# Reordering the head of an eight-core MoE and attention kernel, with blank products on TensorE

## The chip, the cores and the metric

The kernel runs on all eight cores of one Trainium2 chip, one launch, with no traffic between cores. Each core has TensorE (PE in the rows), VectorE (DVE), ScalarE (ACT), GpSimd (POOL) and SyncE (SP), which run their own instruction lists in order and meet only at semaphores. The metric is device time in microseconds (us) of the slowest core. A kernel is run several times and the median counts.

## The reference

Three steps on x of shape (4, 1024, 128), each with a residual:

```python
x = x + 0.5 * ffn(layernorm(x))
x = x + attention(layernorm(x))
x = x + 0.5 * ffn(layernorm(x))
```

`ffn` is a mixture of experts: h = x W_in + b_in; logits = h W_gate + b_gate over 8 experts; the two largest softmax values are kept and made to sum to 1; each expert computes relu(h W1 + b1) W2 + b2 with 512 hidden columns; the weighted sum goes through W_out. `attention` has 16 heads of 8 columns, causal, with the scores multiplied by a value that depends on the clipped distance (0 to 16).

## The kernel before, in words

Two cores share a batch. A core holds eight tiles of 128 tokens in `X`: its own four query tiles and the four that it needs for keys. The first FFN (n = 1) runs on all eight, in two chunks (c = 0, 1) of 512 tokens; attention and the second FFN (n = 2) give the four query tiles.

**Precision.** Products that matter are done in bf16 halves: a value v is split into hi = bf16(v) and lo = bf16(v - hi), and a product takes three matmuls, hi*hi, hi*lo and lo*hi. So nearly everything that TensorE reads is made twice: the hi half by ScalarE, the lo half by VectorE (or GpSimd).

**Head of the first FFN** (the part that the change touches most). SyncE issues all loads (L1490 to L1498): x of chunk 0, constants `k1`, first parameters `p1` (W_in, the gate, W_out and more), then W1 and W2 in four pieces of two experts each, x of chunk 1, and the attention parameters `p2`. VectorE normalises x (`dve_layer_norm`, L241: statistics, a reciprocal root by Newton steps, then `xn`, L270). TensorE transposes the four tiles (L294), ScalarE copies them out of PSUM (`xnT`, L550), TensorE multiplies by W_in in fp32 (`pe_ffn_hidden`, L425), VectorE adds the bias (`h32`, L639), ScalarE makes `t_hi` from `h32` (L555), VectorE `t_lo` (L645).

**Folding.** W_out is multiplied into each expert's W2 once: `pe_fold(e)` (L327) makes the product in PSUM, `act_fold` (L334) the hi half, `dve_fold` (L339) the lo half. The banks are 4 and 5 for experts 0 and 1, then 7 and 6 in turn (`fold_bank`, L317). The bias b2 is folded likewise (`pe_fold_bias`, L347, in bank 7; `dve_fold_bias`, L356, reads it out). A dictionary `reader` remembers who last reads a bank, and `wait_bank` (L236) makes TensorE wait for that reader.

**Order of TensorE in the first FFN** (`ffn_pe`, L439): transposes, hidden, fold 0, gate (`pe_ffn_gate`, L434), fold 1, fold of the bias. Then for each expert e: `up(c, e)` (12 matmuls of 512 columns, L480 to L482), `down` of the expert before (48 matmuls of 128 columns, L497 to L500), and in chunk 0 `pe_fold(e + 2)` (L527). ScalarE makes two results of each quarter of `up` (L604 and L607), VectorE the lo part (L711), the weighted add into `X` (L721) and, between those, small steps of the routing (`route_weights`, L667) or of a layer norm, handed out by `advance`. With chunk 0 and expert 0, VectorE first does the bias fold and nine steps of the routing, then `dve_fold(1)`, then the four lo parts.

**Hand-over to attention.** The keys and queries are projected (`attn_pe_project`, `attn_act_project`, `attn_dve_project`). `attention_dve` (L1459) normalises the second chunk, does the projections in BEHIND (6, 7, 8), then `attn_dve_input(1)` (`t_lo` of the second chunk, L916). The attention itself is a list of events computed ahead (`attention_events`): "B" is the score product of half a stage on TensorE (`pe_event`, L1198, banks 0 to 3), "R" its maximum on VectorE, "M" the combination of maxima, with GpSimd's part in `pool_event` (L1334 to L1341), "S" and "PV" the transposed scores, exponentials and values.

The helper that makes TensorE wait for a bank:

```python
def wait_bank(pe, b):
    if reader[b] is not None:
        pe.wait_ge(*reader[b])
```

Of the kernel before, what the change touches and what calls it, by code (L numbers as in the profile page):

```python
# [14 lines left out]
F32 = mybir.dt.float32  # L15
# [6 lines left out]
P = 128  # L22
# [28 lines left out]
def columns(*widths):  # L51
    at, out = 0, {}
    for name, n in widths:
# [5 lines left out]
K1, K1_ALL = columns(("ident", P), ("shift", 320), ("neg", P), ("qlo", 1), ("klo", 1), ("klo0", 1), ("qbias", 1),  # L59
                     ("kbias", 1), ("pad", 1), ("order", EXPERTS), ("head", 4))  # L60
P1, P1_ALL = columns(("w_in", P), ("w_gate", EXPERTS), ("b_in", 1), ("b_gate", EXPERTS), ("b1", EXPERTS * HT),
                     ("w_out", P), ("b2t", PAIR), ("b_out", P))
P2, P2_ALL = columns(("bo", P), ("rel", CLIP + 1), ("wv", P),
# [26 lines left out]
def build(nc, x, k1, p1, p2, w1, w2, out):  # L90
    ctx = ExitStack()
    with ctx:
# [90 lines left out]
        s_k1, s_p1, s_p2 = sem("constants_loaded"), sem("first_parameters_loaded"), sem("parameters_loaded")  # L183
        s_st1 = [sem(f"w1_staged{k}") for k in range(PIECES)]
# [4 lines left out]
        s_bf = sem("bf16_constants_ready")  # L189
# [49 lines left out]

# [63 lines left out]

        def act_w1_hi(act, k):
            act.wait_ge(s_st1[k], 16)
            act.activation(weights[:, 0, piece(k)], stage[:, 0, piece(k)], ACT.Identity).then_inc(s_hi, 1)

        def pool_w1_lo(pool, k):

            pool.wait_ge(s_hi, k + 1)
            for half in range(2):
                cols = slice(k * PIECE + half * PIECE // 2, k * PIECE + (half + 1) * PIECE // 2)
                ins = pool.tensor_tensor(weights[:, 1, cols], stage[:, 0, cols], weights[:, 0, cols], ALU.subtract)
            ins.then_inc(s_lo, 1)
# [4 lines left out]
        def pe_fold(pe, e):  # L320

            b = fold_bank(e)
            if e % EPP == 0:
                pe.wait_ge(s_st2[e // EPP], 16)
# [114 lines left out]
        def ffn_pe(pe, n):  # L439
# [65 lines left out]
            if n == 1:  # L505
                pe.wait_ge(s_k1, 16)
                pe.wait_ge(s_p1, 16)
                pe_ffn_transposes(pe, n, 0)
                pe_ffn_hidden(pe, n, 0)
                pe_fold(pe, 0)  # L510
                pe_ffn_gate(pe, n, 0)
                pe_fold(pe, 1)
                pe_fold_bias(pe)
            for c in range(CH):
                for e in range(EXPERTS):
                    up(c, e)
                    if e == ROUTE_AT[n, c]:
# [39 lines left out]

        def act_route_exp(act, n, c):
# [4 lines left out]
        def ffn_act(act, n):  # L563
# [7 lines left out]
            if n == 1:  # L571
                act.wait_ge(s_k1, 16)
                act.activation(ident_bf[:], ident, ACT.Identity)
# [1014 lines left out]
```

## Time and profile before

| what | us |
|---|---|
| median of 3 runs | 281.75 (281.12 to 282.04) |
| the profiled execution, its own time | 283.0 |
| its span on the slowest core (core 5) | 281.2 |
| spans of all eight cores | 275.8 to 281.2 |
| TensorE busy on core 5 | 250.8 |
| VectorE busy | 226.9 |
| ScalarE busy | 200.2 |
| GpSimd busy | 83.4 |

The profile is one execution on the slowest core, with times from the start of its span. Busy time of TensorE includes the pipeline of each matmul, so a busy TensorE need not be at its peak; starts of neighbouring matmuls tell its pace.
### The profile page before, as it was taken

The numbers are of one execution on the slowest core, as the hardware profiler recorded it, in microseconds if no ns is written. First come the engines' busy times: TensorE is split into PE (matmuls) and PEld (weight loads), VectorE is DVE, ScalarE is ACT, GpSimd is POOL, SyncE is SP. The second block draws the span as 40 slices with busy tenths as digits, with TensorE's granted clock in tenths as the row PEclk, the third lists the DMA queues.
The fourth block names the chain that finished last, engine by engine and source line by source line (L and its number), as shares of the span: only waits on it lengthen the run. The fifth ranks groups of instructions, "written<-read, shape, count | busy, mean of one in ns | idle before, by whom it ended". The sixth has DMA issues, their size and how long they took to land.

```text
span 281.2 us, 7639 instructions; the slowest of 8 cores (275.8 to 281.2 us)
## 1 busy us (share of the span) xinstructions
PE 250.8 (89%) x2973; PEld 188.8 (67%) x2973; DVE 226.9 (81%) x676; ACT 200.2 (71%) x376; POOL 83.4 (30%) x105
## 2 busy tenths in 40 slices
PE   0489999999999999997499978879999999999894
PEld 0174777767667766663287756746777769988794
DVE  3337899998789999997966788898878847977884
ACT  1328999978899898866566635445666789976980
POOL 6140303000006006345897933333334201400000
PEclk9999999999999999999869999997999999999999
DMA  6995000000000000000000000000000000000000
GB/s 129 192 378 181 3 3 0 2 0 2 3 0 2 3 0 2 0 3 0 0 2 3 3 0 3 2 0 2 3 2 0 2 3 2 2 1 2 21 0 21
DMA packets 3219, 6.94 MB, mean 25 GB/s; under 512 B 240, under 2 KB 1904, under 8 KB 3184
## 3 DMA queue, kind: packets, MB, share of 16 engines
q1 hardware_dynamic: 3184, 6.45, 8.4%
q8 instruction: 24, 0.39, 0.6%
q14 instruction: 11, 0.09, 0.1%
HBM read 6.19 MB, written 0.26 MB: 23 GB/s over the span
## 4 chain that ended last, share of the span: by engine, by line
PE 58%; DVE 24%; ACT 7%; issue 5%; DMA 4%; SPq 1%; DVEq 0%; ACTq 0%
PE PS L1272 7%; DVE mid_lo L711 6%; PE PS L480 5%; PE PS L1254 5%; PE PS L482 4%; PE PS L481 4%; DMA stage_km<-w 4%; PE PS L497 4%; PE PS L499 4%; PE PS L500 4%; PE PS L1257 4%; PE PS L327 3%; PE PS L1222 3%; ACT shared L604 3%; DVE X L721 3%
## 5 line engine op out<-in xcount | busy, mean ns | idle before, releaser
L604 ACT ACTIVATE shared<-PS,par 128x512 f32<-128x512 f32 (+1 forms) x128 | 72.6, 596 | 8.5 <-PE PS L482 6.3
L711 DVE TENSOR_TENSOR mid_lo<-shared,mid_hi 128x512 bf16<-128x512 f32 (+1 forms) x96 | 69.7, 732 | 11.0 <-ACT mid_hi L607 4.7
L1300 ACT ACTIVATE PT<-PS 128x512 f32<-128x512 f32 x80 | 45.2, 596 | 34.4 <-PE PS L1257 20.8
L497 PE MATMUL PS<-weights,mid_hi 128*128 128x128 bf16 x384 | 66.0, 219 | 0.8 <-DVE X L721 0.8
L500 PE MATMUL PS<-weights,mid_lo 128*128 128x128 bf16 x384 | 65.9, 219 | 0.0
L499 PE MATMUL PS<-weights,mid_hi 128*128 128x128 bf16 x384 | 65.9, 219 | 0.0
L607 ACT ACTIVATE mid_hi<-PS,par 128x512 bf16<-128x512 f32 x64 | 46.6, 728 | 0.0
L480 PE MATMUL PS<-t_hi,weights 128*128 128x512 bf16 (+1 forms) x128 | 42.2, 330 | 2.6 <-ACT shared L604 1.9
L481 PE MATMUL PS<-t_lo,weights 128*128 128x512 bf16 (+1 forms) x128 | 42.0, 328 | 0.0
L482 PE MATMUL PS<-t_hi,weights 128*128 128x512 bf16 (+1 forms) x128 | 42.0, 328 | 0.0
L497 PEld LDWEIGHTS PS<-weights,mid_hi 128*128 128x128 bf16 x384 | 37.6, 98 | 3.1 <-DVE X L721 1.0
L499 PEld LDWEIGHTS PS<-weights,mid_hi 128*128 128x128 bf16 x384 | 37.6, 98 | 1.8
L500 PEld LDWEIGHTS PS<-weights,mid_lo 128*128 128x128 bf16 x384 | 37.6, 98 | 0.0
L721 DVE SCALAR_TENSOR_TENSOR X<-PS,route,X 128x128 f32<-128x128 f32 x96 | 27.5, 341 | 1.0 <-PE PS L500 0.9
L1387 DVE CUSTOM_DVE_ANT_0 shared<-PS,A 128x256 f32<-128x256 f32 x64 | 24.3, 418 | 2.8 <-PE PS L1225 2.7
L1272 PE MATMUL PS<-PT,vaug 128*32 128x128 f32 x640 | 26.5, 285 | 0.0
L1005 POOL TENSOR_TENSOR stage_km<-Kfull,c 128x512 bf16<-128x512 bf16 x12 | 14.6, 1248 | 28.9 <-DVE Kfull L990 28.9
L1341 POOL TENSOR_TENSOR shared<-shared,nmr 128x1024 f32<-128x1024 f32 x12 | 22.7, 1892 | 0.9
L480 PEld LDWEIGHTS PS<-t_hi,weights 128*128 128x128 bf16 x128 | 12.6, 99 | 12.8 <-ACT shared L604 2.6
L1222 PE MATMUL PS<-stage_km,QF 128*128 128x256 bf16 (+1 forms) x64 | 19.6, 351 | 1.8 <-DVE mxp L1387 1.8
L1379 DVE TENSOR_REDUCE mxp<-PS 128x2 f32<-128x1024 f32 x16 | 19.2, 1220 | 1.0 <-PE PS L1222 0.7
L1219 PE MATMUL PS<-neg_bf,ident_bf 128*128 128x128 bf16 x64 | 13.6, 227 | 6.9 <-DVE mxp L1387 3.0
(165 smaller groups left out, 456.8 us busy)
## 6 DMA issues: line engine op xcount, KB each, us to landing
stage_km<-w SPq DMA_DIRECT2D x8, 512.0 KB, 13.5
par<-p SPq DMA_DIRECT2D x1, 904.5 KB, 12.8
X<-x SPq DMA_DIRECT2D x2, 256.0 KB, 8.3
c<-k SPq DMA_DIRECT2D x1, 297.0 KB, 5.7
out<-X SPq DMA_DIRECT2D x2, 128.0 KB, 1.9
par<-p SPq DMA_DIRECT2D x1, 236.5 KB, 6.1
```

The lines of the kernel that those rows point to most:

```text
L480: pe.matmul(bank[ht][:, 0:width], w_h, t_hi[:, cols], start=True, stop=False)
L481: pe.matmul(bank[ht][:, 0:width], w_h, t_lo[:, cols], start=False, stop=False)
L482: pe.matmul(bank[ht][:, 0:width], w_l, t_hi[:, cols], start=False, stop=True).then_inc(f["up_full"], 1)
L497: pe.matmul(o, m_h, w2_hi[:, e, ht, :], start=(ht == 0 and t == 0), stop=False, skip_group_check=True)
L499: pe.matmul(o, m_h, w2_lo[:, e, ht, :], start=False, stop=False, skip_group_check=True)
L500: ins = pe.matmul(o, m_l, w2_hi[:, e, ht, :], start=False, stop=(ht == HT - 1), skip_group_check=True)
L604: act.activation(units_of(n, c, q, ht, ht + 1)[:, 0, :], bank[ht][:, 0:width], ACT.Relu, bias=b1[:, HT * e + ht:HT * e + ht + 1]).then_inc ...
L607: act.activation(mid_of(mid_hi, n, q, ht, ht + 1)[:, 0, :], bank[ht][:, 0:width], ACT.Relu, bias=b1[:, HT * e + ht:HT * e + ht + 1]).then_ ...
L711: dve.tensor_tensor(lo, units, hi, ALU.subtract).then_inc(f["lo_dve"], 1)
L721: ins = dve.scalar_tensor_tensor(out=X[:, t0 + k, :], in0=bank[4 + e % 2][:, P * k:P * (k + 1)], scalar=route[:, t0 + k, e:e + 1], in1=X[: ...
L1272: ins = pe.matmul(bank[6][32 * j:32 * (j + 1), o], vaug[:, (1 - kt % 2) * QS + kt // 2, 4 * g + j, :], PT[:, i % RING, j, :], start=(kt == ...
L1300: act.activation(PT[:, i % RING, :, :], bank[4 + i % 2].rearrange("p (j q) -> p j q", j=4), ACT.Exp).then_inc(a["exp_done"], 1)
```

## The change

Seven things are done at once.

1. The columns of `k1` and `p1` are put in another order and each is loaded in two parts, the first part being what the head needs. W1 of the first two experts is loaded expert by expert. The loads are reordered: x(0), k1 first part, p1 first part, W1 of expert 0, p1 second part, W1 of expert 1, W2 piece 0, W1 and W2 piece 1, x(1), W1 and W2 piece 2, k1 second part, p2, W1 and W2 piece 3. Before, 11 loads were issued; now 16.
2. x comes, and the result leaves, in the layout of the SBUF tile: each partition's row is one run of 2048 bytes for a load of x, where before it was four of 512.
3. `t_hi` and `t_lo` of chunk 0 are made from PSUM directly, with the bias added in the same instruction; `h32`, which the gate alone then needs, comes after.
4. TensorE does `up(0, 0)` first, then the gate, fold 0, fold 1 and the bias fold. The lo half of W1 of expert 0 is made by VectorE, the others by GpSimd one expert at a time.
5. On VectorE, for expert 0, eight routing steps come first, then the lo parts with `dve_fold(0)` after the third, then `dve_fold(1)` and `dve_fold_bias`. On ScalarE, folds 0 and 1 come inside and behind the expert's parts, and the two bf16 constants are made at expert 3.
6. TensorE multiplies zeros into bank 3: 30 matmuls of 320 columns while x is loaded, and 3 behind the hidden product. Behind the score products of halves 1, 2 and 3 of attention it multiplies 5, 4 and 4 times 512 columns into bank 7, with the result unused.
7. In `attention_dve`, `attn_dve_input(1)` moves ahead of the last projection in BEHIND.

The diff, cut to its core:

```diff
+        BLANKS = (30, 3)
+        BLANKS_BEHIND = {1: 5, 2: 4, 3: 4}
+
+        def pe_blank(pe, times):
+
+            blank = route_pair[:].rearrange("p t e -> p (t e)")
+            for _ in range(times):
+                pe.matmul(bank[3][:, 0:TILES * PAIR], blank[:, 0:P], blank, start=True, stop=True)
...
+        def act_w1_hi_of(act, e):
+
+            act.wait_ge(s_st1_first if e == 0 else s_st1[0], 16)
+            act.activation(weights[:, 0, expert(e)], stage[:, 0, expert(e)], ACT.Identity).then_inc(s_hi, 1)
...
+        def dve_w1_lo_first(dve):
+            dve.wait_ge(s_hi, 1)
+            dve.tensor_tensor(weights[:, 1, expert(0)], stage[:, 0, expert(0)], weights[:, 0, expert(0)],
+                              ALU.subtract).then_inc(s_lo_first, 1)
+
+        def pool_w1_lo(pool, e):
+
+            pool.wait_ge(s_hi, e + 1 if e < EPP else (e // EPP + 1) * EPP)
+            pool.tensor_tensor(weights[:, 1, expert(e)], stage[:, 0, expert(e)], weights[:, 0, expert(e)],
+                               ALU.subtract).then_inc(s_lo, 1)
...
@@ pe_fold
+            if e == 0:
+                pe.wait_ge(s_fold_in, 16)
...
@@ up
-                if n == 1 and c == 0 and e % EPP == 0:
-                    pe.wait_ge(s_lo, e // EPP + 1)
+                if n == 1 and c == 0:
+                    if e == 0:
+                        pe.wait_ge(s_lo_first, 1)
+                    else:
+                        pe.wait_ge(s_lo, e)
...
@@ ffn_pe
             if n == 1:
+                pe.wait_ge(s_blank, 1)
+                pe_blank(pe, BLANKS[0])
                 pe.wait_ge(s_k1, 16)
                 pe.wait_ge(s_p1, 16)
                 pe_ffn_transposes(pe, n, 0)
                 pe_ffn_hidden(pe, n, 0)
-                pe_fold(pe, 0)
-                pe_ffn_gate(pe, n, 0)
-                pe_fold(pe, 1)
-                pe_fold_bias(pe)
+                pe_blank(pe, BLANKS[1])
             for c in range(CH):
                 for e in range(EXPERTS):
                     up(c, e)
+                    if (n, c, e) == (1, 0, 0):
+                        pe_ffn_gate(pe, n, 0)
+                        pe_fold(pe, 0)
+                        pe_fold(pe, 1)
+                        pe_fold_bias(pe)
...
@@ ffn_act
                 act_ffn_transposed(act, n, 0)
-                act_w1_hi(act, 0)
-                act_ffn_hidden_hi(act, n, 0)
-                act_fold(act, 0)
+                act_w1_hi_of(act, 0)
+                act_first_hidden_hi(act)
+                act_w1_hi_of(act, 1)
...
+                    if (n, c, e) == (1, 0, 3):
+                        act.wait_ge(s_k2, 16)
+                        act.activation(ident_bf[:], ident, ACT.Identity)
+                        act.activation(neg_bf[:], neg, ACT.Identity).then_inc(s_bf, 1)
...
+                        if (n, c, e, k) == (1, 0, 0, 2):
+                            act_fold(act, 0)
                     if (n, c, e) == (1, 0, 0):
+                        act_fold(act, 1)
+                        act_w1_hi(act, 1)
                         act_fold_bias(act)
...
@@ ffn_dve, parts
+                    if (n, c, e, k) == (1, 0, 0, 2):
+                        dve_fold(dve, 0)
...
@@ ffn_dve
                 finish(dve_layer_norm(dve, *CHUNKS[n][0], f["xn_ready"]))
+                dve_w1_lo_first(dve)
+                dve_first_hidden_lo(dve)
                 dve_ffn_hidden(dve, n, 0)
-                dve_ffn_hidden_lo(dve, n, 0)
                 dve_ffn_gate(dve, n, 0)
-                dve_fold(dve, 0)
...
                         if (c, e) == (0, 0):
                             pace = 1
-                            dve_fold_bias(dve)
-                            advance(small, STEPS_TO_EXP - 3)
+                            advance(small, STEPS_TO_EXP - 4)
...
-                    if n == 1 and c == 0 and e < EXPERTS - 1:
+                    if n == 1 and c == 0 and 0 < e < EXPERTS - 1:
                         dve_fold(dve, e + 1)
                     parts(c, e, small, pace)
                     if (n, c, e) == (1, 0, 0):
+                        dve_fold(dve, 1)
+                        dve_fold_bias(dve)
+                    if (n, c, e) == (1, 0, 1):
                         dve_fold_bias_lo(dve)
...
@@ pe_event, kind "B"
                 ins.then_inc(b_full[u], 1)
+                for k in range(BLANKS_BEHIND.get(i, 0)):
+                    if k == 0:
+                        wait_bank(pe, 7)
+                    pe.matmul(bank[7], ident_bf[:], t_hi[:, 0:CHUNK], start=True, stop=True)
...
@@ attention_dve
             for i in BEHIND:
+                if i == BEHIND[-1]:
+                    attn_dve_input(dve, 1)
                 attn_dve_project(dve, i)
-            attn_dve_input(dve, 1)
...
@@ SyncE
             load_x(0)
-            sp.dma_start(c1[:], k1).then_inc(s_k1, 16)
-            sp.dma_start(par1[:], p1).then_inc(s_p1, 16)
-            load_experts(0)
+            sp.dma_start(c1[:, 0:K1_FIRST], k1[:, 0:K1_FIRST]).then_inc(s_k1, 16)
+            sp.dma_start(par1[:, 0:P1_FIRST], p1[:, 0:P1_FIRST]).then_inc(s_p1, 16)
+            load_w1(expert(0), s_st1_first)
+            sp.dma_start(par1[:, P1_FIRST:P1_ALL], p1[:, P1_FIRST:P1_ALL]).then_inc(s_fold_in, 16)
+            load_w1(expert(1), s_st1[0])
+            load_w2(0)
...
-            pool.memset(route_pair[:], 0.0)
+            pool.memset(route_pair[:], 0.0).then_inc(s_blank, 1)
```

## Rows read from the trace of the kernel before

**Rows 1.** All cores: span and mean granted clock of cores 0 and 5.

```profile
core 0: 278.9 us, clock 0.994
core 5: 281.2 us, clock 0.982
```

**Rows 2.** Chain of waits of core 5, 0 to 60 us: start, us, what.

```profile
2.70 12.41 DMA stage_km<-w
...
21.76 0.43 PE PS L481
...
28.05 0.22 PE PS L482
30.94 0.95 PE PS L327 x8
31.89 0.21 PE PS L480
```

**Rows 3.** Timeline of core 5, the head: start, us, engine, line, what [idle before].

```profile
4.54 0.87 DVE L249 BATCH_NORM_STATS2 bn<-X 128x6 f32<-128x128 f32 x4 [4.54 <-DMA X<-x]
8.04 1.11 DVE L270 TENSOR_SCALAR xn<-X,mv,rstd 128x128 f32<-128x128 f32 x4
9.78 0.60 ACT L550 ACTIVATE xnT<-PS 128x512 f32<-128x512 f32 x1 [2.34 <-PE PS L294]
10.43 2.08 PE L425 MATMUL PS<-xnT,par 128*128 128x512 f32 x2 [0.75 <-ACT xnT L550]
13.33 0.63 ACT L555 ACTIVATE t_hi<-h 128x512 bf16<-128x512 f32 x1 [0.72 <-DVE h L639]
28.10 0.22 PE L497 MATMUL PS<-weights,mid_hi 128*128 128x128 bf16 x1
```

**Rows 4.** Timeline of core 2, its first VectorE instruction.

```profile
3.58 0.87 DVE L249 BATCH_NORM_STATS2 bn<-X 128x6 f32<-128x128 f32 x4 [3.58 <-DMA X<-x]
```

**Rows 5.** Timeline of core 5, TensorE at 57 and 63 us.

```profile
57.08 1.02 PE L425 MATMUL PS<-xnT,par 128*128 128x512 f32 x2
...
63.65 1.01 PE L434 MATMUL PS<-par,h 128*128 128x8 f32 x8
```

**Rows 6.** Timeline of core 5, VectorE from the gate to expert 0's first lo part.

```profile
18.77 0.19 DVE L651 TENSOR_TENSOR logits<-PS,par 128x32 f32<-128x32 f32 x1 [3.28 <-PE PS L434]
19.00 0.69 DVE L339 SCALAR_TENSOR_TENSOR weights<-PS,weights 128x512 bf16<-128x512 f32 x1
21.26 0.28 DVE L356 TENSOR_TENSOR b2o<-PS,par 40x128 f32<-40x128 f32 x1 [1.57 <-PE PS L347]
21.47 0.17 DVE L659 TENSOR_REDUCE top<-logits 128x4 f32<-128x32 f32 x1
...
23.24 0.19 DVE L661 TENSOR_TENSOR oh<-oh,c 128x32 f32<-128x32 f32 x1
...
23.95 0.69 DVE L711 TENSOR_TENSOR mid_lo<-shared,mid_hi 128x512 bf16<-128x512 f32 x1
24.56 0.18 DVE L662 TENSOR_REDUCE rt<-oh 128x4 f32<-128x32 f32 x1
```

**Rows 7.** Stretches of core 5: us, busy time of PE, PEld, DVE, ACT, POOL, PEclk, DMA.

```profile
34.00:60.00 26.00, 26.00 (x279) 19.83 (x278) 25.68 (x73) 23.53 (x41) 2.42 (x2) 1.00 0.01 2
...
134.00:138.80 4.80, 2.42 (x22) 1.59 (x22) 4.58 (x17) 3.12 (x6) 4.53 (x7) 1.00 0.00 0
138.80:142.20 3.40, 2.14 (x18) 1.78 (x17) 2.84 (x13) 0.60 (x2) 3.32 (x4) 0.50 0.00 0
142.20:145.60 3.40, 3.40 (x27) 2.83 (x29) 2.16 (x10) 3.10 (x6) 2.90 (x4) 0.50 0.02 5
```

**Rows 8.** Chain of waits of core 5, 105 to 150 us.

```profile
129.35 0.66 DVE QB L981
```

**Rows 9.** Timeline of GpSimd on core 5, the fifth stage's first step.

```profile
153.07 0.20 POOL L1334 CAST M<-nmax 128x4 bf16<-128x4 f32 x1 [1.40 <-DVE nmax L1397]
```

**Rows 10.** DMA issues: KB of each, median us from issue to landing.

```profile
out<-X SPq DMA_DIRECT2D x2, 128.0 KB, 1.9
```

More of the change, by code:

```diff
@@ L56, in columns @@
     return out, at
-K1, K1_ALL = columns(("ident", P), ("shift", 320), ("neg", P), ("qlo", 1), ("klo", 1), ("klo0", 1), ("qbias", 1),
-                     ("kbias", 1), ("pad", 1), ("order", EXPERTS), ("head", 4))
+K1, K1_ALL = columns(("ident", P), ("qlo", 1), ("klo", 1), ("klo0", 1), ("qbias", 1),
+                     ("kbias", 1), ("pad", 1), ("order", EXPERTS), ("head", 4), ("shift", 320), ("neg", P))
 P1, P1_ALL = columns(("w_in", P), ("w_gate", EXPERTS), ("b_in", 1), ("b_gate", EXPERTS), ("b1", EXPERTS * HT),
                      ("w_out", P), ("b2t", PAIR), ("b_out", P))
+K1_FIRST, P1_FIRST = K1["shift"].start, P1["w_out"].start
 P2, P2_ALL = columns(("bo", P), ("rel", CLIP + 1), ("wv", P),
@@ L303, in piece, with expert @@
             return slice(k * PIECE, (k + 1) * PIECE)
+        def expert(e):
+            return slice(e * HID, (e + 1) * HID)
+        def act_w1_hi_of(act, e):
+            act.wait_ge(s_st1_first if e == 0 else s_st1[0], 16)
+            act.activation(weights[:, 0, expert(e)], stage[:, 0, expert(e)], ACT.Identity).then_inc(s_hi, 1)
         def act_w1_hi(act, k):
             act.wait_ge(s_st1[k], 16)
[L307 to L315, printed above, removed]
+            act.activation(weights[:, 0, piece(k)], stage[:, 0, piece(k)], ACT.Identity).then_inc(s_hi, EPP)
+        def dve_w1_lo_first(dve):
[6 more added lines that the diff above has]
+                               ALU.subtract).then_inc(s_lo, 1)
         def fold_bank(e):
@@ L556, in act_ffn_hidden_hi, with act_first_hidden_hi @@
                            ACT.Identity).then_inc(F[n]["hi_ready"], 1)
+        def act_first_hidden_hi(act):
+            act.wait_ge(F[1]["h_full"], 1)
+            act.activation(t_hi[:, tokens_of(1, 0)], bank[INPUT_BANKS[1, 0][1]], ACT.Identity,
+                           bias=b_in).then_inc(F[1]["hi_ready"], 1)
         def act_route_exp(act, n, c):
@@ L646, in dve_ffn_hidden_lo, with dve_first_hidden_lo @@
                               ALU.subtract).then_inc(F[n]["lo_ready"], 1)
+        def dve_first_hidden_lo(dve):
+            dve.wait_ge(F[1]["hi_ready"], 1)
+            dve.scalar_tensor_tensor(out=t_lo[:, tokens_of(1, 0)], in0=bank[INPUT_BANKS[1, 0][1]], scalar=b_in,
+                                     in1=t_hi[:, tokens_of(1, 0)], op0=ALU.add,
+                                     op1=ALU.subtract).then_inc(F[1]["lo_ready"], 1)
         def dve_ffn_gate(dve, n, c):
@@ L819, in ffn_pool @@
             if n == 1:
-                for k in range(PIECES):
-                    pool_w1_lo(pool, k)
+                for e in range(1, EXPERTS):
+                    pool_w1_lo(pool, e)
                 for step in range(4):
@@ L1585 @@
         b, odd = divmod(core, 2)
-        out[b, odd::2] = r.results[core]["out_0"]
+        out[b, odd::2] = r.results[core]["out_0"].transpose(1, 0, 2)
     return out.reshape(BATCH, SEQ, P)
```

39 lines of the change are left out of this document (22 added, 17 removed).

## The prediction

> **What bounds the kernel now.** The spans of the cores come first: core 5 is the slowest, and core 0, whose mean clock was 0.994 and not 0.982, ended 2.3 us sooner [rows 1]. So both the head and TensorE's clock are worth a look. The chain of waits then shows what sets the end of the head: after the issue of the loads it is one DMA (W2 of the first experts) up to 15.11 us, and from there TensorE alone [rows 2]. The reader should see two paces there: the matmuls of `up` start 0.43 us apart at 21.76 and 0.22 apart at 28 and later [rows 2], which for 512 columns are 1.2 and 2.4 GHz. The first matmul of `down(0)` starts at 28.10 [rows 3]. From there TensorE is never idle (26.00 of 26.00 us between 34 and 60), while VectorE has 25.68 and ScalarE 23.53 [rows 7]. So I measure the head by that one time: what `down(0)` gains, plus what TensorE loses after it, reaches the end. The last place is the hand-over. TensorE is busy for 2.42 of 4.80 us from 134, and then its granted clock is 0.50 for 6.8 us [rows 7].
>
> **The head up to the first product.** The statistics of x start at 4.54 when its load lands [rows 3]. Longer runs, and fewer bytes behind x, may bring that forward. Bounds: nothing, and 1.9 us (a load issued at 0.74 that landed as fast as the stores, in 1.9 us [rows 10], would be there at 2.6). On core 2 the same load let VectorE start at 3.58 [rows 4]; I take half of that difference, 0.5, so 4.04. The normalisation keeps its 3.50 us and the four `xn` their 1.11 [rows 3]: 8.65. Copying out started 0.63 after the last `xn` (9.15 to 9.78) with TensorE at 1.2 GHz; I take 0.42 at full clock. `xnT` 0.60 and a semaphore give 9.72; the hidden product takes 1.02 instead of 2.08 [rows 3, 5]; `t_hi` 0.63 [rows 3] and `t_lo` 0.69 (as a lo part [rows 6]) with their semaphores end at 12.15. That is the start U of `up(0, 0)`. The 30 blanks are free as long as TensorE only waits for x: 320 columns at the two paces are 0.27 or 0.13 us, 4.0 to 8.0 us from about 1.1, so they end between 5 and 9.1, around the time of the last `xn`.
>
> The loads don't bind here. Through W2 of the first experts, 1814 KB had landed at 15.11, a mean of 120 KB per us; 674 KB are now needed for the first product, which that rate brings by 5.6 us, and 1590 KB for fold 0, by 13.2. Fold 0 comes at U + 3.4 = 15.5. SyncE issues five more loads, but the four that the head needs are still its first four. If one were late by a few us, the wait of the next part would cover it for the folds.
>
> **The wait that replaces the old one.** TensorE now runs `up(0, 0)` (12 matmuls at 0.21 to 0.22 [rows 2], 0.216: 2.6), the gate (1.01 [rows 5]), folds 0 and 1 (0.95 each [rows 2]) and the bias fold, done at about U + 5.6 = 17.75. Next in its list, before `up(0, 1)`, is `pe_fold(2)`. Its bank is 7, whose reader is now `dve_fold_bias`, and that has moved behind all of expert 0's VectorE work. VectorE waits for the gate, at U + 3.65. Then: gate to first step 0.23 (18.77 to 19.00), eight routing steps 1.77 (21.47 to 23.24), three times a lo part and a step, 0.61 + 0.20, then `dve_fold(0)` 0.61, the last lo part and step 0.81, `dve_fold(1)` 0.61, bias 0.28 [rows 6]. That is U + 10.4; I add 0.3 for GpSimd's work beside it: 22.85. So TensorE stands idle for about 5.1 us. Queued behind the wait are fold 2 and `up(0, 1)`, and behind those ScalarE's parts of expert 1. `down(0)` comes after fold 2 (0.95) and `up(0, 1)` (2.6): 26.45 at full clock.
>
> **The clock behind that wait.** A stretch half empty was followed by 0.50 for 6.8 us [rows 7]; an idle 5.1 us is emptier. Bounds: no fall costs nothing; a whole 6.8 us of work at half costs 3.4. I take a fall in the middle of the idle time, which leaves 4.4 us of work at half: 2.2. `down(0)` then starts, in effect, at 28.65: 0.55 later than 28.10.
>
> **The hand-over.** `t_lo` of the second chunk moves ahead of one projection of 0.66 [rows 8]: -0.66, as ScalarE's next results wait for it. The blanks there (5, 4 and 4 of 0.216, so 1.1, 0.9 and 0.9 us) fit into gaps in which TensorE waits for VectorE's maxima. If the clock stays at 1.00, the gain is at most half of the busy time in the two stretches at 0.50, (2.14 + 3.40) / 2 = 2.8 [rows 7], and at least nothing. GpSimd had only 1.40 us of idle time before the fifth stage [rows 9], so it becomes the bound: I take -1.4.
>
> **The rest.** The two bf16 constants move to ScalarE's expert 3, 0.6 us beside a TensorE that is never idle; without that cover they would cost 0.6. W1's lo halves one expert at a time on GpSimd are ready long before use: nothing. The stores in longer runs save perhaps 0.1 of 1.9 [rows 10] (bounds 0 and 0.5).
>
> **Sum.** +0.55 - 0.66 - 1.4 - 0.1 = -1.6 on core 5. The profiled execution's own 283.0 (281.2 span and 1.8 around it) becomes 281.4. The median of the runs shown is 281.75, 1.25 lower, so I forecast 280.15, written 280.2.
>
> **Rivals.** (a) The clock does not fall in the wait, or falls so early that it is back: the 2.2 go, 278.0. For it speaks that the cores differ in when their clock fell; against, that the slowest of eight counts.
> (b) The first product runs at 1.2 GHz, and the kernel is slower. No row has a matmul of zeros, and between blanks and `up(0, 0)` TensorE does little but four transposes and the hidden product. If at U the matmuls start 0.43 apart, `up(0, 0)` costs 2.6 more and with it the gate and everything on VectorE; a hidden product at half adds 1.06. That is 282.8 to 283.9, say 283.2. It makes the kernel slower than before from 1.6 us on: with the hidden product at half (1.06), a fifth of `up(0, 0)` at half is enough. Against it: full pace did come after matmuls packed this densely [rows 2].
> The Trainium skill (TensorE: Matmul & The Clock Gate, Part 4: PE-mode transpose) says that a transpose does not count as busy TensorE in the way a matmul does. By that rule rival (b) is likelier than I make it, since four transposes stand in that gap, and the time would be its 283.2. No row shown here decides it.
> (c) The blanks of the hand-over don't hold the clock: only the reorder remains, 281.6, no change.
> (d) The change does less than its order of instructions says, in that fold 2 does not wait: idle and fall vanish, 7.1 us less, 273.1. The dictionary of readers speaks against it.
>
> **Chances.** Forecast 0.50, (a) 0.20, (b) 0.14, (c) 0.12, (d) 0.04. About 0.3% (0.85 us, so below 280.9 or above 282.6) is what a measurement of this kernel can tell from no change. Of the forecast's half, 0.38 is below 280.9 and 0.12 within. (a) and (d) are faster, (c) is the same with 0.02 on the faster side, (b) slower but for 0.02. That is faster 0.64, same 0.24, slower 0.12. The range runs from (a) with x another 1.0 us sooner, 277.0, to 282.7; it leaves out (d), most of (b) and the edges of the others. The forecast's own range is 279.2 to 281.2.
>
> **What the profile would show.** `up(0, 0)` on core 5 near 12 us with starts 0.216 apart; if 0.43, it is (b). An idle stretch of some 5 us of TensorE ahead of fold 2, released by VectorE's L356 instruction: if it is under 2 us, the main step is wrong. PEclk 0.50 for part of 20 to 30 us: if 1.00, it is (a). `down(0)` at 26.5 to 29.5 on all cores, which would lie closer together than now. PEclk 1.00 in the 12 us behind the first scores, and GpSimd without idle time there. I am wrong if `down(0)` comes before 25, or if TensorE waits after it for loads or for VectorE.

## The result, and the profile after

The changed kernel takes 286.38 us (median of 4 runs, 285.76 to 286.66) against 281.89 us (281.12 to 282.14) for the kernel before, measured beside it: ratio 1.0161, 95% interval 1.0134 to 1.0187. It is slower by 4.5 us, where 280.2 was forecast. The profiled execution took 286.44 us, with a span of 284.6. Executions in which one die ran at a lower clock throughout are left out of all comparisons.

The spans of the cores come first (span, mean granted clock of TensorE).

```profile
core 0: 284.6 us, clock 0.970
...
core 6: 282.7 us, clock 0.976
```

All eight cores now lie within 1.9 us, where they spread over 5.4 us before, and the mean clock is lower than on either core of [rows 1]. So something costs all cores the same, and TensorE spends more time at 1.2 GHz.

The chain of waits of core 0, the slowest, over the first 36 us (start, us, what) answers to [rows 2].

```profile
0.74 2.98 DMA X<-x
...
9.03 1.28 ACT L582
...
14.34 0.43 PE PS L509
...
20.11 0.20 DVE logits L701
...
27.69 0.20 DVE b2o L381
27.89 0.14 issue
28.03 2.05 PE PS L352 x8
```

The loads have gone from the chain: only x is left, and it lands at 3.7. The reader should see four things instead: a piece of ScalarE of 1.28 us behind the transposes; the first product (L508 to L510) at 0.43 between starts; VectorE alone from 20.11 to 27.89 (the routing steps, the lo parts and the bias add); and then fold 2, which takes 2.05 where it took 0.95 [rows 2].

The timeline of core 0 (start, us, engine, line, what [idle before]) says what the pieces are; it answers to [rows 3, 6]. L450 is the hidden product, L508 to L510 are `up`, L352 is a fold and L525 the first line of `down`.

```profile
3.74 0.87 DVE L261 BATCH_NORM_STATS2 bn<-X 128x6 f32<-128x128 f32 x4 [3.74 <-DMA X<-x]
9.03 1.28 ACT L582 ACT_TABLE_LOAD   x1 [9.03 <-PE PS L306]
10.97 1.12 PE L450 MATMUL PS<-xnT,par 128*128 128x512 f32 x2 [2.05 <-ACT xnT L582]
13.76 0.59 PE L508 MATMUL PS<-t_hi,weights 128*128 128x512 bf16 x1 [1.25 <-DVE t_lo L694]
20.11 0.19 DVE L701 TENSOR_TENSOR logits<-PS,par 128x32 f32<-128x32 f32 x1 [5.84 <-PE PS L459]
...
23.41 0.68 DVE L761 TENSOR_TENSOR mid_lo<-shared,mid_hi 128x512 bf16<-128x512 f32 x1
24.36 2.71 POOL L337 TENSOR_TENSOR weights<-stage_km,weights 128x512 bf16<-128x512 f32 x2 [9.79 <-ACT weights L327]
24.71 1.35 DVE L761 TENSOR_TENSOR mid_lo<-shared,mid_hi 128x512 bf16<-128x512 f32 x1
25.98 1.11 DVE L728 TENSOR_TENSOR rt<-top 128x4 f32<-128x4 f32 x1
27.61 0.27 DVE L381 TENSOR_TENSOR b2o<-PS,par 40x128 f32<-40x128 f32 x1
28.03 2.05 PE L352 MATMUL PS<-par,stage_km 128*128 128x128 f32 x8 [5.73 <-DVE b2o L381]
...
34.05 0.22 PE L525 MATMUL PS<-weights,mid_hi 128*128 128x128 bf16 x1
```

TensorE stands idle for 5.73 us ahead of fold 2, released by the bias add `b2o`, as forecast. But that add ends at 27.88 and not at 22.85, and `down(0)` starts at 34.05 instead of 28.10 [rows 3].

Last, stretches of core 0 (columns as in [rows 7]): the head, and then the four that answer to [rows 7], the last three of them counted from the first scores.

```profile
5.80:12.60 6.80, 4.39 (x23) 2.24 (x21) 3.12 (x14) 2.86 (x4) 0.00 (x0) 1.00 0.96 264
12.60:19.40 6.80, 5.64 (x16) 2.50 (x16) 1.41 (x2) 4.54 (x8) 1.15 (x1) 0.50 0.97 360
19.40:26.20 6.80, 2.90 (x24) 2.52 (x23) 5.82 (x18) 3.18 (x5) 1.84 (x2) 1.00 0.51 163
26.20:33.10 6.90, 5.07 (x16) 3.02 (x17) 2.72 (x5) 3.58 (x7) 3.13 (x3) 0.51 0.01 2
...
40.00:66.00 26.00, 26.00 (x278) 19.81 (x277) 23.77 (x68) 22.66 (x41) 2.27 (x2) 1.00 0.01 2
139.70:144.50 4.80, 4.71 (x34) 2.79 (x35) 4.58 (x17) 2.66 (x5) 4.55 (x7) 1.00 0.02 3
144.50:147.90 3.40, 2.27 (x27) 1.86 (x25) 3.29 (x15) 1.34 (x4) 3.32 (x4) 1.00 0.00 0
147.90:151.30 3.40, 3.36 (x51) 2.50 (x53) 2.91 (x15) 3.08 (x7) 3.16 (x6) 1.00 0.00 0
```

On core 0 the clock of the head is up while TensorE multiplies blanks, down for all of the first product, up again while TensorE mostly waits, and down for fold 2 and most of `up(0, 1)`. At the hand-over it stays at 1.00, where it was 0.50 for 6.8 us [rows 7].

The other cores differ in when the first fall came, between 10.9 and 13.7 us. On cores 2, 3, 5 and 7 it came early enough to slow the hidden product too, which took 1.45 to 2.08 us there. Core 2:

```profile
10.98 2.08 PE L450 MATMUL PS<-xnT,par 128*128 128x512 f32 x2 [2.05 <-ACT xnT L582]
```

On cores 2 to 7 the clock was back for the last one to five of the 12 matmuls of the first product. Cores 0 and 1, on which all 12 ran at half, are the slowest two.

So the 3.4 us between the two spans (281.2 and 284.6) fall into two parts. Up to `down(0)` the slowest core lost 34.05 - 28.10 = 5.95. From there to the end it took 281.2 - 28.1 = 253.1 before and 284.6 - 34.05 = 250.55 now: 2.55 gained. Both kernels take 95.3 us from `down(0)` to the statistics of the second chunk, so the 2.55 lie behind that point, at the hand-over and after it.

### The profile page after: what moved, and what is told of

Its sections match the earlier page's. It is cut to its first block, busy times and chain, and to the rows that moved or that the text cites. A ratio compares the mean times of both kernels' runs of the same rounds, so it can differ in the third digit from the quotient of the medians.

```text
span 284.6 us, 7743 instructions; the slowest of 8 cores (282.7 to 284.6 us)
## 1 busy us (share of the span) xinstructions
PE 258.5 (91%) x3019; PEld 191.4 (67%) x3019; DVE 227.8 (80%) x677; ACT 200.7 (71%) x377; POOL 82.5 (29%) x104
## 4 chain that ended last, share of the span: by engine, by line
PE 59%; DVE 26%; ACT 8%; issue 5%; DMA 1%; DVEq 0%; ACTq 0%
PE PS L1331 7%; DVE mid_lo L761 7%; PE PS L508 5%; PE PS L509 5%; PE PS L510 5%; PE PS L525 5%; PE PS L1313 4%; PE PS L528 4%; PE PS L527 4%; PE PS L1316 4%; PE PS L1277 3%; ACT shared L644 3%; DVE X L773 3%; PE PS L352 2%; PE PS L1280 2%
## 5 line engine op out<-in xcount | busy, mean ns | idle before, releaser
L525 PE MATMUL PS<-weights,mid_hi 128*128 128x128 bf16 x384 | 66.0, 219 | 0.8 <-DVE X L773 0.8
L508 PE MATMUL PS<-t_hi,weights 128*128 128x512 bf16 (+1 forms) x128 | 43.5, 340 | 3.8 <-ACT shared L644 1.9
L647 ACT ACTIVATE mid_hi<-PS,par 128x512 bf16<-128x512 f32 x64 | 45.9, 717 | 0.0
L509 PE MATMUL PS<-t_lo,weights 128*128 128x512 bf16 (+1 forms) x128 | 43.3, 338 | 0.0
L510 PE MATMUL PS<-t_hi,weights 128*128 128x512 bf16 (+1 forms) x128 | 43.2, 338 | 0.0
L525 PEld LDWEIGHTS PS<-weights,mid_hi 128*128 128x128 bf16 x384 | 37.6, 98 | 3.1 <-DVE X L773 1.0
L1331 PE MATMUL PS<-PT,vaug 128*32 128x128 f32 x640 | 26.2, 282 | 0.0
L508 PEld LDWEIGHTS PS<-t_hi,weights 128*128 128x128 bf16 x128 | 12.9, 101 | 14.1 <-issue 4.0
L1277 PE MATMUL PS<-stage_km,QF 128*128 128x256 bf16 (+1 forms) x64 | 19.0, 342 | 1.7 <-DVE mxp L1446 1.7
L337 POOL TENSOR_TENSOR weights<-stage_km,weights 128x512 bf16<-128x512 f32 x7 | 8.4, 1219 | 39.2 <-ACT weights L327 31.2
## 6 DMA issues: line engine op xcount, KB each, us to landing
par<-p SPq DMA_DIRECT2D x1, 904.5 KB, 12.2
```

The costliest lines, as they stand in the source:

```text
L508: pe.matmul(bank[ht][:, 0:width], w_h, t_hi[:, cols], start=True, stop=False)
L509: pe.matmul(bank[ht][:, 0:width], w_h, t_lo[:, cols], start=False, stop=False)
L510: pe.matmul(bank[ht][:, 0:width], w_l, t_hi[:, cols], start=False, stop=True).then_inc(f["up_full"], 1)
L525: pe.matmul(o, m_h, w2_hi[:, e, ht, :], start=(ht == 0 and t == 0), stop=False, skip_group_check=True)
L647: act.activation(mid_of(mid_hi, n, q, ht, ht + 1)[:, 0, :], bank[ht][:, 0:width], ACT.Relu, bias=b1[:, HT * e + ht:HT * e + ht + 1]).then_ ...
L1331: ins = pe.matmul(bank[6][32 * j:32 * (j + 1), o], vaug[:, (1 - kt % 2) * QS + kt // 2, 4 * g + j, :], PT[:, i % RING, j, :], start=(kt == ...
```

## The experiments

Two theories stood at the start. **W**: the head was lost to TensorE's wait ahead of fold 2. **C**: it was lost to the half clock under the first product, and to what follows from that. A third suspect is the table load in front of ScalarE's first ACTIVATE. A ratio is to the kernel before in the same set; differences between ratios are turned into us with 281.9.

**The bias added early.** VectorE's bias add moves from behind expert 0's parts to behind its first routing steps.

```diff
                             advance(small, STEPS_TO_EXP - 4)
+                            dve_fold_bias(dve)
...
                         dve_fold(dve, 1)
-                        dve_fold_bias(dve)
```

> The changed kernel with one instruction moved: VectorE adds the folded bias (which frees bank 7) right behind its gate steps, before expert 0's parts. Theory W (the head was lost mainly to TensorE's wait of 5.7 us ahead of fold 2): fold 2 starts near 22.7 instead of 28.03 on core 0, up(0,1) runs at 0.216 us a matmul, down(0) starts at 26.2 to 27 instead of 34.05, and the time is 286.4 - 7.5 = 279 us; if the clock still falls behind it, up to 282.2. Rival C (the half clock under the first product and what follows from it is the loss, the wait only covers it): fold 2 is early but down(0) then waits for VectorE's parts, not before 30, and the time is 283 us or more.

Measured: 280.1 us, ratio 0.9939 (0.9922 to 0.9957). That is 6.3 us less than the changed kernel, for one moved instruction (the wait and the fall of the clock behind it together). The timeline and a stretch of core 1, the slowest:

```profile
22.76 1.13 PE L352 MATMUL PS<-par,stage_km 128*128 128x128 f32 x8 [0.47 <-DVE b2o L381]
23.72 0.38 PE L508 MATMUL PS<-t_hi,weights 128*128 128x512 bf16 x1
23.94 0.38 PE L509 MATMUL PS<-t_lo,weights 128*128 128x512 bf16 x1
...
26.31 0.22 PE L525 MATMUL PS<-weights,mid_hi 128*128 128x128 bf16 x1
```

```profile
12.80:19.60 6.80, 6.02 (x18) 2.94 (x18) 1.29 (x2) 4.17 (x7) 1.16 (x1) 0.50 0.99 363
19.60:26.30 6.70, 6.23 (x42) 4.47 (x43) 5.68 (x19) 3.37 (x6) 1.95 (x2) 1.00 0.51 170
```

The wait is 0.47 instead of 5.73, and `up(0, 1)` runs at 0.22 between starts: with the idle time the second fall of the clock is gone too. The first product is still at 0.50. Theory W holds with its numbers (`down(0)` at 26.31 of 26.2 to 27). The time is 1 us above its 279, because part is given back: from `down(0)` to the second chunk's statistics core 1 takes 97.3 us, where core 0 took 95.3 in the changed kernel. TensorE now waits 1.4 us in all for ScalarE's `mid_hi`, where it waited 0.3 us, which is 1.1 of these 2.0 us.

**The clock held up to the first product.** Twelve blanks more between the transposes and the hidden product, and 8 instead of 3 behind it.

```diff
                 pe_ffn_transposes(pe, n, 0)
+                pe_blank(pe, 12)
                 pe_ffn_hidden(pe, n, 0)
-                pe_blank(pe, BLANKS[1])
+                pe_blank(pe, 8)
```

> The changed kernel with 12 more blank matmuls between the transposes and the hidden product and 8 instead of 3 behind it, to keep TensorE's granted clock at 1.00 up to the first product. Theory C (first product at half clock): up(0,0) has 0.216 us between starts instead of 0.427, which is 2.5 us, the gate follows 2.7 us sooner, the bias sum comes near 24.9 instead of 27.6 and down(0) at 31 or sooner: 283.4 us, and down to 281 if the fold and up(0,1) behind the wait are then at full clock. Rival W (only the wait matters, the clock before it is covered by it): up(0,0) faster, but down(0) within 0.5 of 34 and 286 us. If the blanks don't hold the clock: 0.427 again and 286.4 us.

Measured: 284.25 us, ratio 1.0084 (1.0063 to 1.0105), 2.2 us less than the changed kernel. Core 1:

```profile
13.84 0.38 PE L508 MATMUL PS<-t_hi,weights 128*128 128x512 bf16 x1 [0.57 <-DVE t_lo L695]
14.05 0.38 PE L509 MATMUL PS<-t_lo,weights 128*128 128x512 bf16 x1
...
25.34 2.05 PE L352 MATMUL PS<-par,stage_km 128*128 128x128 f32 x8 [5.73 <-DVE b2o L381]
27.18 0.63 PE L508 MATMUL PS<-t_hi,weights 128*128 128x512 bf16 x1
27.60 0.63 PE L509 MATMUL PS<-t_lo,weights 128*128 128x512 bf16 x1
```

On all eight cores the clock stayed up until 21.8 or later, and here the first product has 0.21 between starts. So blanks do hold the clock, and the first product at half clock is on the path, as C says. But the wait of 5.73 is untouched, and the clock now falls in it: fold 2 takes 2.05 and `up(0, 1)` begins with 0.42 between starts. `down(0)` comes at 30.3 to 31.9 on the eight cores, about the 31 that C gave, and the time is 0.9 above its 283.4. C and W are both terms of the sum, and W is the larger.

**The table load early.** ScalarE's conversion of the identity goes back to being its first instruction.

```diff
                 act.wait_ge(s_k1, 16)
+                act.activation(ident_bf[:], ident, ACT.Identity)
                 act.wait_ge(s_p1, 16)
                 act_ffn_transposed(act, n, 0)
...
                         act.wait_ge(s_k2, 16)
-                        act.activation(ident_bf[:], ident, ACT.Identity)
```

> The changed kernel with ScalarE's conversion of the identity put back to its place as ScalarE's first instruction, so that the 1.28 us table load in front of ScalarE's first ACTIVATE no longer stands behind the transposes. Theory T (1.28 us of the head are that table load): the copy of xnT starts near 9.1 instead of 10.3, up(0,0) 1.2 to 1.3 us sooner, and everything behind it too: 285.1 us. Rival (the first product waits for W1's halves, or the clock's fall moves with it and gives nothing or more): 286.4 us, or 283 if the clock is kept because the gap ahead of the hidden product is shorter.

Measured: 283.41 us, ratio 1.0049 (1.0031 to 1.0067), 3.2 us less than the changed kernel, where 1.3 is the table load itself. Where the load stood before the change, on core 5 of the kernel before, and what this kernel's core 4 shows:

```profile
0.73 1.28 ACT L573 ACT_TABLE_LOAD   x1 [0.73 <-PEq L1577]
6.93 0.31 ACT L573 ACTIVATE ident_bf<-c 128x128 bf16<-128x128 f32 x1 [4.92 <-DMA c<-k]
```

```profile
0.74 1.28 ACT L611 ACT_TABLE_LOAD   x1 [0.74 <-PEq L1645]
9.03 0.60 ACT L582 ACTIVATE xnT<-PS 128x512 f32<-128x512 f32 x1 [4.41 <-PE PS L306]
9.68 1.12 PE L450 MATMUL PS<-xnT,par 128*128 128x512 f32 x2 [0.75 <-ACT xnT L582]
12.46 0.38 PE L508 MATMUL PS<-t_hi,weights 128*128 128x512 bf16 x1 [1.25 <-DVE t_lo L694]
12.68 0.38 PE L509 MATMUL PS<-t_lo,weights 128*128 128x512 bf16 x1
```

In both, the load ran while ScalarE waited for the constants. TensorE's gap ahead of the hidden product shrinks from 2.05 to 0.75, and then the clock survives on all eight cores, until 20.1 us or later, without any more blanks: the first product runs at 0.22. The four transposes stand where they stood, so they alone did not take the clock down. So the moved table load cost its 1.28 us and, through that gap, the clock of the first product. My second alternative (283) came out. The short gap does not make it certain. By the start of the first product the clock had fallen on all eight cores in the profiles of the three kernels with blanks and the gap of 2.05 (the changed one, the bias early, the old order of the loads). With 0.75 it fell on none here and on none with bias and table load early together, but on two of eight in each of the last two kernels below. And in nine of the eleven other runs of this kernel a core or more has a mean clock of 0.970 or 0.976, as all cores of the changed kernel have, so it may have come there on some core.

The Trainium skill (ScalarE: Activation LUTs, What ACT_TABLE_LOAD costs) gives about 1.28 us for the load, which agrees with the row, and 1.38 us of draining on top for a switch of sets. The second part is not seen at this first load: `xnT` starts at 10.32, right behind 9.03 + 1.28.

**The hand-over alone, and its two parts.** Three kernels carry the kernel before with a part of the change at the hand-over. The first has both parts:

```diff
                 ins.then_inc(b_full[u], 1)
+                for k in range(BLANKS_BEHIND.get(i, 0)):
+                    if k == 0:
+                        wait_bank(pe, 7)
+                    pe.matmul(bank[7], ident_bf[:], t_hi[:, 0:CHUNK], start=True, stop=True)
...
             for i in BEHIND:
+                if i == BEHIND[-1]:
+                    attn_dve_input(dve, 1)
                 attn_dve_project(dve, i)
-            attn_dve_input(dve, 1)
```

> The kernel before with the hand-over part of the change alone: the lo part of the second chunk moved ahead of one projection, and the blank matmuls behind the band scores of blocks 1 to 3. The head, the loads and the layout stay as before. Theory H (the change's hand-over is worth 2 us or more and its head lost the rest): first score to fifth maximum 16.6 instead of 18.7 us on core 5, no granted clock of 0.50 between 134 and 146, 281.9 - 2.4 = 279.5 us. Rival (the gain there needs the later head, or comes from the loads): 281 to 282 us.

Measured: 280.03 us, ratio 0.9938 (0.9914 to 0.9962). The second has the lower hunk only:

> The kernel before with the lo part of the second chunk moved ahead of one projection at the hand-over, and nothing else. My sum gives this 0.66 us: 281.2. Theory H2 (the blanks carry most of the gain at the hand-over): 281.2 to 281.9, and the clock still falls there on all cores. Rival (shortening the gap alone keeps the clock): no 0.50 between 134 and 146 and 280 us, as with both parts.

Measured: 281.68 us, ratio 0.9981 (0.9960 to 1.0002). The third has the upper hunk only:

> The kernel before with the blank matmuls behind the band scores of blocks 1 to 3, and nothing else. Theory (the blanks carry the hand-over's gain by keeping the clock at 1.00, the reorder adds half a us): no 0.50 between 134 and 146, first score to fifth maximum 16.6 us, and 1.3 to 1.5 us less than before: 280.7. Rival (neither part does it alone, since the gap before the scores is 0.7 us longer): the clock still falls and 281.5 us or more.

Measured: 280.70 us, ratio 0.9941 (0.9924 to 0.9957). Stretches around the first scores: core 7 with both parts, core 2 with the reorder alone, core 2 with the blanks alone.

```profile
137.90:141.30 3.40, 2.27 (x27) 1.85 (x25) 3.29 (x17) 1.35 (x4) 3.32 (x4) 1.00 0.00 0
141.30:144.70 3.40, 3.36 (x51) 2.50 (x52) 2.91 (x15) 3.08 (x7) 3.16 (x6) 1.00 0.02 5
```

```profile
137.60:141.00 3.40, 2.21 (x16) 1.73 (x17) 2.84 (x12) 0.40 (x2) 3.25 (x4) 0.50 0.02 5
141.00:144.40 3.40, 3.40 (x26) 2.85 (x26) 2.36 (x11) 3.10 (x6) 2.94 (x4) 0.50 0.00 0
```

```profile
124.00:127.50 3.50, 1.86 (x9) 0.71 (x9) 2.73 (x5) 1.57 (x4) 2.61 (x3) 1.00 0.00 0
127.50:130.90 3.40, 3.40 (x14) 1.49 (x13) 2.79 (x8) 2.55 (x5) 2.10 (x3) 0.50 0.00 0
```

With both parts the clock stays up there on all eight cores and 1.75 us (interval 1.1 to 2.4) are gained on the old head, less than the 2.4 of theory H and more than its rival's 0 to 0.9. So the change's own hand-over is good, and the head lost the rest. The reorder alone leaves the fall on all eight cores, and its gain can't be told from nothing. The blanks alone give 1.7 us. On two of eight cores (2 and 3, at 127.5 and 129.8) the clock then fell earlier, ahead of the first scores, behind a wait of 0.95 us for `t_lo` that the reorder shortens to 0.30; with both parts none fell there.

**No blanks in the head.**

```diff
-        BLANKS = (30, 3)
+        BLANKS = (0, 0)
```

> The changed kernel without the 33 blank matmuls of the head (it computes the same). Theory (the blanks raise the clock only for the transposes and the hidden product, and not for the first product): hidden product 2.1 instead of 1.1 us, up(0,0) at 0.427 us a matmul as with them and about 1.1 us later, the same wait ahead of fold 2, 287.5 us. Rival A (the blanks do nothing): 286.4. Rival B (the blanks set when the clock falls, so that without them it rises once during up(0,0) and stays): down(0) at 32 or sooner, 284 us or less.

Measured: 287.61 us, ratio 1.0192 (1.0161 to 1.0223), 0.9 us more than the changed kernel; on core 5 the hidden product takes 2.07 and the first product starts at 14.84 with 0.43 between starts. In this kernel the 33 blanks bought about one us, as expected, and nothing for the first product. The intervals of the two ratios overlap a little; the rows agree with the times: `down(0)` comes 0.8 us later on the mean of the eight cores (33.9 against 33.1).

**The old order of the loads.**

```diff
             sp.dma_start(c1[:, 0:K1_FIRST], k1[:, 0:K1_FIRST]).then_inc(s_k1, 16)
+            sp.dma_start(c1[:, K1_FIRST:K1_ALL], k1[:, K1_FIRST:K1_ALL]).then_inc(s_k2, 16)
             sp.dma_start(par1[:, 0:P1_FIRST], p1[:, 0:P1_FIRST]).then_inc(s_p1, 16)
+            sp.dma_start(par1[:, P1_FIRST:P1_ALL], p1[:, P1_FIRST:P1_ALL]).then_inc(s_fold_in, 16)
...
             load_w2(0)
+            load_x(1)
             load_w1(piece(1), s_st1[1])
...
```

> The changed kernel with its loads issued in the order of the kernel before (constants and first parameters whole before W1, the second half of x before the second pieces, p2 before the third). Theory (the loads don't bind the head): up(0,0) and fold 0 start within 0.3 us of the changed kernel's, 286.4 us within 0.5. Rival (W1 of expert 0 or W2 comes too late): ScalarE's first half of W1 later than 10.8, or fold 0 later than 20, and 287.5 us or more.

Measured: 286.85 us, ratio 1.0160 (1.0125 to 1.0195): no difference from the changed kernel's 1.0161. The order of the loads decides nothing here; the splits and the layouts stayed, and what they are worth is not shown. (Before the change SyncE issued 13 loads and not 11, so the 16 of now are three more, and not five.)

**Bias and table load early together.** The two edits above in one kernel.

> The changed kernel with both single edits: the folded bias added early and ScalarE's table load ahead of x. Theory (wait, half clock and table load are three separate terms of the head): up(0,0) near 12.4 at 0.216 us a matmul, fold 2 near 19, down(0) near 22.6 instead of 26.3 with the early bias alone, so 280.1 - 3.7 = 276.4 us where nothing else is late. Rival (behind an early down(0) TensorE catches up with ScalarE, loads or W1's halves, as the 1.4 us of waits for ScalarE with the early bias alone suggest): half or more of the 3.7 us is given back before the second chunk, 278 to 280 us.

Measured: 277.1 us, ratio 0.9813 (0.9779 to 0.9846), 9.8 us less than the changed kernel; the two edits alone gave 6.3 and 3.2, so they add up. It beats both kernels. `down(0)` starts at 22.70 on the slowest core, core 7, near the 22.6 expected:

```profile
22.70 0.22 PE L525 MATMUL PS<-weights,mid_hi 128*128 128x128 bf16 x1
```

From there to the statistics of the second chunk it takes 97.2 us, so 1.9 us are given back against the changed kernel; the early bias alone gave back as much (97.3), so the further 3.6 us come through to the end, and the rival is out.

**The same without the head's blanks.**

> The changed kernel with the folded bias early and the table load early, but without the 33 blank matmuls of the head. Theory (the blanks are worth little in the changed kernel only because the clock they raise is lost in the gap that the table load makes; without that gap they carry the first product): without them the hidden product takes 2.1 us, up(0,0) has 0.427 us between starts, down(0) comes near 26 instead of 22.7, and the time is 277.1 + 3 to 4 = 280 to 281 us. Rival (the blanks are worth their 1.1 us and no more, as in the changed kernel): 278.2 us.

Measured: 279.46 us, ratio 0.9898 (0.9877 to 0.9919). Here the blanks are worth 2.4 us, against 0.9 in the changed kernel: less than the 3 to 4 that I expected, more than the rival's 1.1. `down(0)` came at 24.7 to 26.6 on the eight cores, with 0.43 between the starts of the first product, so the mechanism is the expected one. About a us of the later start was made up behind it, and the rows show where: the kernel with both edits lost the clock again near 184 on six of its eight cores, which took 252.5 to 252.6 us from `down(0)` to their end, while its other two took 251.6. Here seven cores have no such fall and take 251.6. The other runs say the same by their mean clocks: 0.999 or 1.000 on all cores without the blanks, 0.993 or 0.994 on some core of each with them. So that us was lost far behind the head; why the kernel without the head's blanks escapes that fall is not shown.

**The routing exponential later.** Added to the kernel with both edits: ScalarE's `act_route_exp` moves from behind expert 0 to behind the first part of expert 1.

```diff
-                    if (n, c, e) == (1, 0, 0):
-                        act_route_exp(act, 1, 0)
...
+                        if (n, c, e, k) == (1, 0, 1, 0):
+                            act_route_exp(act, 1, 0)
```

> The changed kernel with bias and table load early, and ScalarE's routing exponential moved from behind expert 0 to behind the first part of expert 1, so that ScalarE no longer idles 2.9 us for VectorE's routing step ahead of W1's second pieces and expert 1's parts. Theory (behind the early down(0) the next bound is that wait: TensorE waits 1.5 us in all for ScalarE's results): TensorE's waits at L508 go, 276.0 us. Rival (VectorE, at 10.0 of 10.0 us busy there, is the bound as well): 277 us.

Measured: 276.06 us, ratio 0.9791 (0.9760 to 0.9822). On core 0 the exponential waits 0.33 us for VectorE instead of 2.9, TensorE's waits for `mid_hi` are gone, and `down(0)` to the second chunk's statistics takes 96.0 instead of 97.2. So ScalarE's wait was the next bound. The intervals of the two ratios overlap; the rows carry this reading, not the times. In the profiled execution, the slowest of the six (278.53), two cores lost the clock in the head again, core 2 for 3.4 us from 12.2 and core 6 for 6.8 us from 11.4:

```profile
core 6: 276.7 us, clock 0.981
```

The other seven ended at 272.4 to 274.1.

**Blanks ahead of a later gap.** Eight more, ahead of the wait for VectorE near 181 us.

```diff
+                if i == 31:
+                    wait_bank(pe, 7)
+                    for _ in range(8):
+                        pe.matmul(bank[7], ident_bf[:], t_hi[:, 0:CHUNK], start=True, stop=True)
                 if i >= 2:
                     pe.wait_ge(b_free[u], i // 2)
```

> The last one with 8 more blank matmuls ahead of the 32nd piece of the scores, where TensorE waits 1.9 us for VectorE's maximum and the clock then is 0.50 for 3.4 us on most cores. Theory: no 0.50 near 184 on any core, up to half of 3.4 us of TensorE's work, of which the cores without that fall show 1.0 to 1.6 us: 1 us below the last one, 275 us. Rival (the blanks delay the stage behind them or the clock falls later instead): the same as the last one or slower.

Measured: four runs of 274.81 to 277.10 us, ratio 0.9787 (0.9756 to 0.9817): not told apart from the kernel without them. The fall near 184, which four cores of the last kernel had, is gone on all eight. From `down(0)` to their end those four took 251.3 us and the other four 250.4; here all eight take 250.4 to 250.6. So the blanks are worth 0.7 to 0.9 us on a core that had the fall, near the 1 expected, and six cores ended at 272.4 to 272.8. The slowest two are the ones that lost the clock in the head:

```profile
core 5: 274.1 us, clock 0.994
core 6: 274.4 us, clock 0.994
```

There it fell for 3.4 us from 12.3 and 12.4, as the first product began. So the head is still on the edge, and the slowest of eight cores decides. The longer blanks of the second experiment would be the next step; they were not run with this kernel.

## Why the prediction was wrong

**The step that failed: "TensorE now runs `up(0, 0)` (12 matmuls at 0.21 to 0.22", that is, at full clock.** It ran at 1.2 GHz. What took the clock down was a term that the forecast put at nothing: "The two bf16 constants move" brought a table load of 1.28 us onto the path, and with it a longer gap of TensorE ahead of the hidden product. Rival (b) had the mechanism, the first product at 1.2 GHz, at a chance of 0.14, and gave it 283.2. The forecast's steps to `down(0)`, against core 0:

| step | forecast | measured | difference |
|---|---|---|---|
| start of `up(0, 0)` | 12.15 | 13.76 | 1.61 |
| from there to the gate on VectorE | 3.65 | 6.35 | 2.70 |
| gate to the end of the bias add `b2o` | 7.05 | 7.77 | 0.72 |
| from there to `down(0)` (fold 2, `up(0, 1)`) | 5.80 | 6.17 | 0.37 |
| `down(0)` | 28.65 | 34.05 | 5.40 |

- **Start of the first product, 1.61.** x landed 0.30 sooner than I took, of which 0.04 were left when `xnT` could be copied (9.03 against 9.07). Then came the 1.28 us of the table load. I cost the move at 0.6 us beside a busy TensorE, and did not ask what stood at their old place: they were ScalarE's first ACTIVATE, and the load in front of it had run at 0.73, while ScalarE waited for its first data. The other 0.36 is in the hidden product (1.12 for 1.02), `t_hi` and `t_lo` (0.06 more each) and semaphores. Half clock of the hidden product, the other half of rival (b), came on four of the eight cores and not on core 0, where it took 1.12.
- **The first product at 0.427 instead of 0.216, and the gate behind it, 2.70.** This is on the path because VectorE's whole chain starts at the gate. The experiment that took the table load away shows the cause: with a gap of 0.75 instead of 2.05 ahead of the hidden product, the clock stayed up on all cores. Blanks between held it as well. With 0.75 it could still be lost, as two later kernels show on two cores each.
- **VectorE's chain, 0.72.** I added 0.3 for GpSimd, and its place was dearer: the last lo part and its step took 2.30 for my 0.81, 1.49 more. The two instructions took 1.35 and 1.11, while GpSimd's L337 ran from 24.36 to 27.07. Such a lo part takes 0.68 by itself, and the step in the kernel before, on core 5 without GpSimd beside it:

```profile
26.88 0.15 DVE L678 TENSOR_TENSOR rt<-top 128x4 f32<-128x4 f32 x1
```

That the sum is off by only 0.72 is luck in part: the three lo parts with their steps before took 2.10 for my 2.43. All eight cores show the two slow instructions. The Trainium skill (GPSIMD Engine Reference, Specifications) says that GpSimd's access to SBUF contends with VectorE instructions that have two SBUF inputs; both of the two are such, and the rows agree. `dve_fold`, whose other input lies in PSUM, took 0.68 to 0.69 beside GpSimd too.
- **The clock behind the wait, 0.37.** I took 2.2 lost; on core 0 the whole of fold 2 and about eight of the 12 matmuls of `up(0, 1)` ran at half. The bias-early kernel shows that the fall hangs on the wait: without it, no fall.

**What held.** The wait ahead of fold 2 is there, with its cause (bank 7, `b2o`) and its size: 5.73 for 5.1. The cores lie closer together. The order of the loads doesn't bind. The hand-over and the end gained 2.55 for the forecast 2.16. Both terms of the hand-over stand within what was measured: the reorder gives 0.5 alone (interval from a gain of 1.1 to nothing) for my 0.66, and the blanks 1.7 (1.2 to 2.1) for my 1.4. Whether they add up is not shown, since the 1.75 of both has an interval of 1.1 to 2.4. Rival (c), blanks that don't hold the clock, and rivals (a) and (d) are out (the idle time and the fall that (d) takes away are 5.1 + 2.2 = 7.3, not 7.1). Items 2 to 4 of the change were not run by themselves, so what each of them gives in the head is not shown.

**The sum again.** 5.40 more at `down(0)` and 0.39 less behind it make the forecast's 281.4 for a profiled execution into 286.4, and it took 286.44. The other 1.2 of the miss is the 1.25 that I took off because the median of the runs shown lay below the profiled execution; of the changed kernel both are 286.4. I had priced rival (b) as the forecast plus its 2.6 and part of 1.06; the table load and what the other terms took beyond the forecast (1.61, 0.72 and 0.37 in the table) were in no case of mine, so its 283.2 fell 3 us short as well. And the wait that I did foresee, with the clock behind it, is the largest single loss: the one edit that removes it turns the change from 4.5 us slower to 1.7 faster.

## What to carry to other kernels

When an instruction moves, look at what hangs on its old place: here ScalarE's first ACTIVATE had a table load in front of it, which ran at 0.73 while ScalarE waited for the constants, and at 9.03, behind the transposes, once the copy of `xnT` was the first. (Why it ran ahead of the one wait and behind the other is not shown.) Blanks that raise TensorE's clock early are worth little if it falls again ahead of the product that is to profit. In these runs the clock went with TensorE's gap ahead of the hidden product: with 2.05 us the clock was lost on all eight cores, with 0.75 it was kept on most, and with 0.42, and more blanks behind it too, on all. So walk the list of gaps between the last blank and that product. And when a wait is foreseen by its cause, first ask whether one moved instruction takes it away; here that was worth more than all the rest.

## What the runs showed that I had not expected

- A moved 1.28 us instruction cost 3.2 us, because the gap that it made took the clock of the first product (12 matmuls, 2.6 us at full clock), and a chain on another engine began at the end of that work.
- Blanks on rows of zeros raise the granted clock: with them its first record of 1.00 came at 4.1 to 6.9 us on the eight cores of the changed kernel, and without them not before 16.5 us on any core.
- The same 33 blanks were worth 0.9 us or 2.4 us, in two kernels that differ in a gap of 1.3 us behind them and in the early bias. With its blanks the second kernel lost about a us to the fall near 184, which it escaped without them; but for that the 2.4 would be near 3.4.
- At the hand-over the blanks alone left two of eight cores with a fall in an earlier gap.
- A 128x4 subtraction on VectorE took 1.11 us beside a GpSimd subtraction and 0.15 us without.
